# Thirty idle identity products on TensorE before and behind the first turn of x

## What was changed

PE's list begins with `heat.22` ahead of `turn_x.0`, and has `heat.8` between `turn_x.0` and `turn_x.1`. `heat` waits for the identity and multiplies it, read as bf16, with itself: 128x128 weights, 256 columns, into a bank that nothing uses yet (`pt_bank[1]`). All other steps keep their order on all engines; the remaining lines of the list are only wrapped anew.

```diff
 PE_STEPS = """
-turn_x.0 turn_x.1 turn_x.2 turn_x.3 begin.0 begin.1 begin.2 begin.3 project.Q0@0 ...
+heat.22 turn_x.0 heat.8 turn_x.1 turn_x.2 turn_x.3 begin.0 begin.1 begin.2 begin.3 project.Q0@0 ...
...
+            def heat(times):
+                pe.wait_ge(ident_set, 1)
+                both = ident[:].bitcast(BF16)
+                for _ in range(times):
+                    nc.tensor.matmul(pt_bank[1][:, 0:2 * P], both[:, 0:P], both, start=True, stop=True)
...
+                if name == "heat":
+                    heat(int(at))
```

More of the change, by code:

```diff
@@ L128 @@
 PE_STEPS = """
[L129 to L148, removed]
@@ L149 @@
-out.3@5 turn.0@7 turn_o.1@6 scores.3@7 turn.1@7 turn.2@7 values.0@7 turn.3@7 out.0@6 turn_o.0@7 out.1@6 values.1@7
-out.2@6 turn_o.1@7 out.3@6 out.0@7 out.1@7 out.2@7 out.3@7 y.mean y.turn fill.6 unit.0 unit.1 unit.2 unit.3 unit.4
-turn_h.0 unit.5 turn_h.1 unit.6 unit.7 unit.8 turn_h.2 unit.9 turn_h.3 unit.10 unit.11"""
+heat.22 turn_x.0 heat.8 turn_x.1 turn_x.2 turn_x.3 begin.0 begin.1 begin.2 begin.3 project.Q0@0 project.Q1@0
+project.Q2@0 project.Q3@0 project.V0@0 project.V1@0 project.V2@0 project.V3@0 project.K0@1 project.K1@1 project.K2@1
@@ new lines @@
+project.K3@1 project.Q0@1 project.Q1@1 warm.10 project.Q2@1 warm.3 project.Q3@1 turn_v@0 project.V0@1 project.V1@1
+project.V2@1 scores.0@0 scores.1@0 project.V3@1 project.K0@2 scores.2@0 project.K1@2 turn.0@0 project.K2@2 scores.3@0
+project.K3@2 project.Q0@2 project.Q1@2 project.Q2@2 turn.1@0 turn.2@0 project.Q3@2 project.V0@2 turn.3@0 turn_v@1
+project.V1@2 project.V2@2 values.1@0 project.V3@2 project.K0@3 scores.0@1 scores.1@1 project.K1@3 scores.2@1
+project.K2@3 project.K3@3 turn_o.1@0 turn.0@1 project.Q0@3 scores.3@1 project.Q1@3 turn.1@1 project.Q2@3 out.0@0
@@ new lines @@
+turn.2@1 project.Q3@3 project.V0@3 scores.0@2 turn_v@2 project.V1@3 turn.3@1 project.V2@3 out.1@0 project.V3@3
+scores.1@2 scores.2@2 project.K0@4 out.2@0 values.1@1 project.K1@4 project.K2@4 scores.3@2 project.K3@4 turn.0@2
+project.Q0@4 out.3@0 turn_o.1@1 project.Q1@4 turn.1@2 project.Q2@4 scores.0@3 turn.2@2 project.Q3@4 project.V0@4
+scores.1@3 turn_v@3 project.V1@4 turn.3@2 project.V2@4 out.0@1 scores.2@3 project.V3@4 turn.0@3 project.K0@5 out.1@1
+project.K1@5 project.K2@5 values.1@2 out.2@1 scores.3@3 turn.1@3 project.K3@5 project.Q0@5 out.3@1 turn_o.1@2
@@ new lines @@
+project.Q1@5 project.Q2@5 scores.0@4 scores.1@4 turn.2@3 project.Q3@5 project.V0@5 out.0@2 turn_v@4 project.V1@5
+project.V2@5 turn.3@3 out.1@2 project.V3@5 values.1@3 project.K0@6 project.K1@6 scores.2@4 project.K2@6 out.2@2
+project.K3@6 turn_o.1@3 turn.0@4 project.Q0@6 scores.3@4 project.Q1@6 turn.1@4 project.Q2@6 out.3@2 turn.2@4
+scores.0@5 project.Q3@6 scores.1@5 project.V0@6 scores.2@5 turn.3@4 turn_v@5 project.V1@6 project.V2@6 out.0@3
+values.1@4 out.1@3 turn.0@5 project.V3@6 scores.3@5 project.K0@7 out.2@3 turn_o.1@4 turn.1@5 project.K1@7 project.K2@7
@@ new lines @@
+out.3@3 turn.2@5 project.K3@7 project.Q0@7 turn_v@6 scores.0@6 project.Q1@7 scores.1@6 project.Q2@7 turn.3@5
+project.Q3@7 scores.2@6 project.V0@7 out.0@4 values.1@5 out.1@4 scores.3@6 turn.0@6 project.V1@7 out.2@4 project.V2@7
+turn_o.1@5 out.3@4 turn.1@6 project.V3@7 turn.2@6 turn.3@6 out.0@5 values.1@6 out.1@5 turn_v@7 out.2@5 scores.0@7
+scores.1@7 scores.2@7 out.3@5 turn.0@7 turn_o.1@6 scores.3@7 turn.1@7 turn.2@7 values.0@7 turn.3@7 out.0@6 turn_o.0@7
+out.1@6 values.1@7 out.2@6 turn_o.1@7 out.3@6 out.0@7 out.1@7 out.2@7 out.3@7 y.mean y.turn fill.6 unit.0 unit.1
@@ L154, in steps @@
+unit.2 unit.3 unit.4 turn_h.0 unit.5 turn_h.1 unit.6 unit.7 unit.8 turn_h.2 unit.9 turn_h.3 unit.10 unit.11"""
 def steps(text, emit):
```

## The program it belongs to

```python
def _layernorm(x, axis=-1, eps=1e-05):
    ...
    return (x - m) / jnp.sqrt(v + eps)
...
q = hidden_states @ _dequant(q_codes, q_scales)      # 32 heads of 128
k = hidden_states @ _dequant(k_codes, k_scales)      # 8 groups
v = hidden_states @ _dequant(v_codes, v_scales)
...
scores = jnp.einsum('bhqd,bhkd->bhqk', q, k) * scale + mask[None, None]
attn = jax.nn.softmax(scores, axis=-1)
out = jnp.einsum('bhqk,bhkd->bhqd', attn, v)
return out @ _dequant(o_codes, o_scales)
...
x = x + _L0_attn_ref(_layernorm(x, axis=-1), ...)
x = x + _L0_ffn_ref(_layernorm(x, axis=-1), ...)
```

## Where the time went without the edit

| what | value |
|---|---|
| median time | 177.09 us |
| profiled execution, its own time | 177.03 us |
| its span on the slowest core (core 4) | 175.2 us |
| spans of cores 0 to 7 | 174.0, 173.5, 174.3, 174.0, 175.2, 172.8, 173.8, 173.4 us |
| mean granted TensorE clock | 0.990 on core 4, 1.000 on the others |
| PE busy from 10.8 to 16 us, cores 0 to 7 | 5.14, 4.68, 5.20, 4.85, 5.13, 4.41, 4.68, 4.64 us |
| granted clock on core 4, 26.4 to 30 us | 0.53 (1.00 on the others) |
| core 4, DMA share from 16 to 20 us | 1.01 |
| core 4, DVE busy in 24 to 28 and 28 to 32 us | 3.79 and 3.98 of 4 us |

### One profiled run, no edit

How to read it: one execution, slowest core, us unless ns; L and a number is a source line. 1 busy time by engine, 2 the same in 40 slices (tenths; PEclk the granted TensorE clock), 3 DMA queues, 4 the chain that set the end, 5 groups by cost and what they waited for, 6 DMA issues and landing times.

```text
span 175.2 us, 3705 instructions; the slowest of 8 cores (172.8 to 175.2 us)
## 1 busy us (share of the span) xinstructions
PE 156.5 (89%) x1231; PEld 121.5 (69%) x1231; DVE 143.1 (82%) x380; ACT 126.3 (72%) x280; POOL 112.1 (64%) x62
## 2 busy tenths in 40 slices
PE   0169959989999999999999999999989999999992
PEld 0159446446677877688868868867769978888971
DVE  0694999879689879989969989979789699928951
ACT  3064583999998999769689986998565679458510
POOL 1024629984999999999999999999599900000000
PEclk9999996999999999999999999999999999999999
DMA  5999999544199999940799999846309920000001
GB/s 136 261 290 336 317 323 346 204 129 176 20 343 297 337 346 308 326 191 0 239 279 311 297 331 333 369 144 193 155 0 357 367 122 0 0 0 0 4 0 60
DMA packets 6210, 36.12 MB, mean 206 GB/s; under 512 B 688, under 2 KB 944, under 8 KB 2992
## 3 DMA queue, kind: packets, MB, share of 16 engines
q1 hardware_dynamic: 6192, 35.89, 61.7%
HBM read 35.62 MB, written 0.26 MB: 205 GB/s over the span
## 4 chain that ended last, share of the span: by engine, by line
PE 75%; ACT 8%; DVE 6%; DMA 4%; issue 4%; SPq 1%; DVEq 0%; ACTq 0%
PE bank L1015 11%; PE bank L965 10%; PE bank L975 8%; PE bank L1041 7%; PE bank L961 6%; PE bank L1082 6%; PE bank L1083 6%; PE bank L1084 5%; PE bank L994 4%; DMA up<-x 4%; ACT part L635 3%; PE bank L1002 2%; PE bank L1058 2%; PE bank L1023 2%; DVE yt L794 2%
## 5 line engine op out<-in xcount | busy, mean ns | idle before, releaser
L794 DVE SCALAR_TENSOR_TENSOR yt<-bank,scales_sb,yt 128x128 f32<-128x128 f32 x112 | 31.1, 344 | 2.6 <-PE bank L1041 2.5
L430 POOL TENSOR_SCALAR codes<-codes_in 128x2048 f16<-128x2048 int32 (+1 forms) x15 | 23.3, 1552 | 5.2 <-DMA codes_in<-qkv_codes 4.2
L757 DVE SCALAR_TENSOR_TENSOR acc<-bank,scales_sb,acc 128x512 f32<-128x512 f32 x32 | 24.0, 749 | 3.1 <-PE bank L965 1.3
L965 PE MATMUL bank<-xt_hi,codes 128*128 128x512 f16 x60 | 22.9, 382 | 1.0 <-ACT part L635 0.3
L965 PE MATMUL bank<-xt_lo,codes 128*128 128x512 f16 x60 | 22.7, 379 | 0.0
L975 PE MATMUL bank<-roped 128*128 128x128 f32 (+3 forms) x64 | 22.5, 446 | 0.2 <-DVE lowest L767 0.2
L455 POOL TENSOR_TENSOR swapped<-swapped,rope_sb 128x1024 f32<-128x1024 f32 x8 | 19.0, 2370 | 5.4 <-ACT swapped L647 5.4
L961 PE MATMUL bank<-xt_hi,codes 128*128 128x128 f16 x128 | 18.1, 225 | 3.0 <-ACT part L635 2.6
L1015 PE MATMUL bank<-v_sb,pt 128*128 128x128 f32 x160 | 19.8, 278 | 0.7 <-ACT pt L482 0.7
L653 ACT ACTIVATE probs<-probs,lowest 128x128 f32<-128x128 f32 (+3 forms) x32 | 18.3, 573 | 2.6 <-DVE lowest L767 2.5
L738 DVE SCALAR_TENSOR_TENSOR pair<-bank,scales_sb,part 128x128 f32<-128x128 f32 x64 | 17.9, 344 | 2.6 <-PE bank L961 2.3
(11 more groups left out here) (133 smaller groups left out, 404.5 us busy)
## 6 DMA issues: line engine op xcount, KB each, us to landing
codes_in<-qkv_codes SPq DMA_DIRECT2D x8, 1024.0 KB, 10.5
codes_in<-o_codes SPq DMA_DIRECT2D x8, 1024.0 KB, 9.9
codes_in<-qkv_codes SPq DMA_DIRECT2D x8, 512.0 KB, 8.3
codes_in<-down_w SPq DMA_DIRECT2D x1, 3584.0 KB, 15.2
up<-up_w SPq DMA_DIRECT2D x3, 1024.0 KB, 15.7
gate<-gate_w SPq DMA_DIRECT2D x3, 1024.0 KB, 16.1
up<-x SPq DMA_DIRECT2D x4, 256.0 KB, 4.7
rope_sb<-rope SPq DMA_DIRECT2D x1, 1024.0 KB, 16.3
```

The costliest lines, as they stand in the source:

```text
L430: last = ops.tensor_scalar(dst, src, -8.0, 1.0, ALU.add, ALU.mult)
L757: last = nc.vector.scalar_tensor_tensor(out=dst, in0=src[:], scalar=by, in1=so_far, op0=ALU.mult, op1=ALU.add)
L794: nc.vector.scalar_tensor_tensor(out=yt[:, nb], in0=out_bank(nn)[:, nb * OWN:(nb + 1) * OWN], scalar=o_sc[:, nb, nn:nn + 1], in1=yt[:, nb] ...
L965: last = nc.tensor.matmul(dst[:], wk[:, kb], xx[:, kb], start=xx is xt_hi, stop=xx is xt_lo)
```

## Expected

It took the middle as PE-bound and DVE as nearly full from the first waits to 32 us. About 0.8 us off those waits, 0.6 us net, plus a little from core 4, gave 176.2 us, range 174.8 to 177.6 us.

## Timing with the edit

About level: a run takes 0.48% less time than it did.

The changed kernel takes 176.19 us (median of 8 runs, 175.85 to 176.43) against 177.12 us for the kernel before, timed beside it (8 runs, 176.59 to 183.15). The ratio is 0.9952, with a 95% interval of 0.9935 to 0.997. Timed again later, against new runs of the kernel before, the same kernel came to 0.9973 (0.9955 to 0.9991). So the gain is real and small, 0.5 to 0.85 us.

A forecast was written before the change was run, and what follows sets the result against it.

The forecast's parts named there:

- sum of 0.6 us net: Start of the kernel: ACT's and DVE's first waits shrink by about 0.8 us, some is taken back, 0.6 us net remains.
- little from core 4: A small extra gain, not sized separately, from core 4, whose half clock at 26.4 us may or may not return.
- The main cause: First 17 us: PE runs at the 1.2 GHz level; warm, turns and key products together shrink by up to 1.4 + 1.4 us.
- The step that failed: Ahead of the second turn: all thirty idle products, 22 and 8, were priced as one block for the warming gain.
- The strongest counter-way: PE cold again by the first turn, half clock near 24 us on more cores: costs about 1.2 us, 178.3 us; no separate chance.
- The idle products are free: Before the turns: 22 end by 6.2 us, eight take 0.9 us warm or 1.7 us cold, delaying by at worst 0.1 us.
- DVE as the floor: DVE sets xt_lo.1 to .3 from 12.91 to 15.01 us, hardly moving; the last eight key products follow by 0.5 us.
- The other term: Start of the kernel: ACT's and DVE's first waits, both ended by PE, shrink by about 0.8 us.
- A sign: Early PE warmth was said to agree with the spans: core 5, warmest early, 172.8 us; core 2, 174.3 us.
- The give-back: From the first waits to 32 us: DVE nearly full carries most gain on; DMA and Pool's conversions take some back.

## Review

### Why the prediction was right, and where a step missed

The kernel became 0.3 to 0.5% faster because on most cores TensorE's clock is up at the second transposition of x or soon behind it, so that ACT's and DVE's first work on its products starts 0.65 us sooner in the mean. It is the eight idle products just ahead of that transposition that do it: alone they gave 0.9955 and, timed again, 0.9983, where the whole change gave 0.9952 and 0.9973. Below, a "turn" is the transposition of one tile of x, the "key products" are the first products behind the turns, ACT scales them as soon as they come, and "arrival" is when DVE begins with the last tile of x.

- **The size.** I forecast 176.2 us, 0.9 us under the first timing of before, and 176.19 us was measured, ratio 0.9952. Part of that agreement is luck of the one timing: timed again, the same change gave 0.9973, about 0.5 us. My sum of 0.6 us net lies between the two (0.85 and 0.48 us). The "little from core 4", which took the forecast from 0.6 to 0.9 us, was mis-sized: core 4 was the slowest core before because x arrived there last, at 9.32 us against 8.60 in the mean; its half clock near 26 us cost 0.1 us.
- **The main cause holds: cold turns and cold key products.** Early in the kernel PE ran at its 1.2 GHz level: twelve turns in 2.79 us, key products 107 ns apart. With the change they take 1.91 to 1.98 us, and the products are 55 ns apart on seven of eight cores (in a second profile the clock held on five of eight). ACT's first scaled key product moved from 6.58 to 5.93 us behind arrival (mean over the cores; 6.10 in the second profile), and the span behind the first masked scores stayed at 142.4 us. That it is the work of the idle products, not their presence, was shown with thirty products of 8 columns in place of 256: ratio 1.0006, turns back at 2.79 us. The Trainium skill, page "TensorE: Matmul & The Clock Gate", Part 1, "What's actually happening", says that "the default state is throttled, and activity releases the throttle". The trace agrees, with turns that start at 1.2 GHz after 6 to 8 us of idleness.
- **The step that failed: which products do it.** The prediction priced all thirty as one block. The 22 ahead of the first turn are worth nothing: alone they gave 1.0002. They do bring the 2.4 GHz level (alone, the first turn took 0.63 us on six cores in place of 1.09), but then PE had only that turn between two idle stretches, 1.80 and 2.39 us on core 1, and on six of eight cores the granted clock was at 0.50 before the second turn began, on the other two soon after. The 8 between the first and the second turn, alone, gave 0.9955 on one chip and 0.9983 on another; there the full change gave 0.9973 and its cores' mean span was 173.39 us against 173.43 us with the 8 alone and 173.86 us before.
- **The strongest counter-way came half true.** I wrote that PE might be cold again by the first turn, that the clock would drop to half near 24 us on more cores, and that this would cost 1.2 us. With the 22 alone the clock does fall again, but behind the first turn, and there the kernel is as slow as before, not slower. The half clock near 26 us was not seen on any core of the changed kernel's first profile, and it was priced far too high: core 4 of the kernel before had it, and from ACT's first key product to the first masked scores it took 16.35 us where seven cores without it took 16.25 or 16.26 us. There it cost 0.1 us. But with 30 and 20 idle products the slowest core had what I feared: PE waited 1.95 us for late codes, the granted clock was 0.50 from 22 to 25 us, and that core took 12.26 us from POOL's conversion of these codes to the masked scores where one with the same wait and the full clock took 11.77 us. A half clock that lies on the chain cost 0.5 us there, still under half of the 1.2 us.
- **The idle products are free: right, with little to spare.** I said that they would delay the second turn by 0.1 us at worst. It began 1.53 to 1.58 us behind arrival, before and after the change. But the sum was short: the 22 ended at 6.42 us where I had 6.2 at the latest, and the eight took 1.92 us cold where I had 1.7. With sixteen in their place and none ahead of the first turn the second turn began 2.86 us behind arrival on the slowest core, and the ratio was 1.0001.
- **DVE as the floor: right, with a term mis-sized.** I said that the last key products would follow the last low half of x (xt_lo), which DVE sets, closely. ACT starts 0.38 us behind it. But I took the end of xt_lo as nearly fixed, and it also moved, by 0.22 us: three xt_lo steps took 1.88 us in place of 2.10 behind turns that no longer ran cold. The other term, from xt_lo to ACT, shrank by 1.01 us on core 4, where I had said 0.8, and by 0.42 us in the mean over the cores, as cores 1, 5 and 7 had hardly anything to win (0.37 to 0.42 us before).
- **A sign that was read too simply.** I took the spans of cores 5 and 2 before (172.8 and 174.3 us) for the price of cold work. Of these 1.5 us, 0.70 us is the later arrival of x on core 2 (8.72 against 8.02 us) and 0.73 us the way from there to ACT's first key product.
- **The give-back: right.** Of the 0.65 us that are saved up to ACT's first key product, 0.16 us are gone by the first masked scores. With 30 and 20 idle products in place of 22 and 8 every core had the short 0.38 us, and still the ratio was 0.9968: 0.46 of 0.73 us were given back, almost all on two cores (17.96 and 18.02 us between the two points in place of 16.26), and these are the two where a DMA of codes landed late; on the slowest of them it landed at 20.23 us, PE waited for POOL's conversion, and about 0.5 us of its loss is the half clock behind that wait. The chain of the changed kernel's slowest core has a DMA of codes as well (until 17.77 us), but that core took its usual 16.26 us, so there the codes cost nothing; it was slowest because x arrived late there, at 9.77 us against 9.05 in the mean. That the codes are what catches the gain is read from these traces; no run took that transfer away.

### What to carry to other kernels

Put idle products in the last gap before the work that matters, and ask whether a later gap undoes the earlier ones: here the 8 in the last gap brought the gain, and the 22 ahead of the gap before it brought none. Measure each group alone, since a useless one hides behind a useful one; and size them by the cold duration (0.22 to 0.24 us each here at 256 columns, the tail included), so that they end before the data come: 8 brought the gain, 16 gave nearly all of it back. In a kernel on several cores the time is that of the unluckiest one, so read such a start-up cost core by core, against the arrival of its data, and from more than one profile: the same kernel kept the clock up on seven cores in one and on five in the other.

### What the runs showed of the hardware that was not expected

- The granted clock reads 1.00 from the start of the span although the first turns run at 1.2 GHz (key products 107 ns apart). It shows a low clock only once it has risen and fallen again: with the 22 alone 0.50 between 10 and 14 us, at the same spacing. A mean clock of 1.000 for a core does not say that it was never cold, and the kernels with the lower mean clock here (0.982 over the cores with the 22 alone, 0.998 before) are not the slower ones.
- In the changed kernel, core 0's clock was high for the turns (1.98 us for twelve) and fell in the midst of the key products, at full work. Its stretches:

```profile
8.00:10.00 2.00, 0.45 (x5) 1.00 1.07 311
10.00:12.00 2.00, 1.84 (x14) 0.97 0.96 295
12.00:14.00 2.00, 2.00 (x20) 0.50 0.99 303
14.00:16.00 2.00, 1.53 (x16) 0.68 0.95 299
```

  PE was busy for only 0.45 us of the stretch from 8 to 10 us, and the fall came about 2 us later, when it was busy again. That core alone kept 1.01 us between xt_lo and ACT. The sparse stretch does not explain the fall by itself: core 1 of the same execution was idle from 8 to 10 us, and its granted clock stayed at 1.00. What decides it is open.
- Cold work right up to the turns does not always raise the clock for them: with the 8 products alone, core 3 had no gap ahead of the second turn, and its twelve turns took 2.79 us all the same.
- The clock's rise differs from core to core in one kernel: before the change the distance from xt_lo to ACT lay between 0.37 and 1.41 us for the same list of steps.
